# Second sort packed densely: 416 gathers of relation summed as 440 parts of chunk and tile

**Trace summary.** The page is one execution under the profiler, slowest core; times in us unless marked ns, Lnnn a source line. Parts: engine busy times, 40 slices in busy tenths (PEclk is TensorE's granted clock), DMA queues, the critical chain, the costliest instruction groups (busy, mean ns, idle before and its releaser), DMA issues.

```text
span 1853.3 us, 23050 instructions
## 1 busy us (share of the span) xinstructions
PE 1417.9 (77%) x6382; PEld 964.7 (52%) x6382; DVE 1178.7 (64%) x2881; ACT 606.5 (33%) x1757; POOL 1272.0 (69%) x1335
## 2 busy tenths in 40 slices
PE   5688467788888887699999956676677676677992
PEld 3344356555655555577785433443334333366992
DVE  6999767798788877786613034544444444477555
ACT  0699211156566654233333310000000000025435
POOL 0677677777777777778856457777777777714566
PEclk9899789989899998899999989879976867757996
DMA  4011233345544443302003573333333333305456
GB/s 99 7 33 34 74 105 107 105 119 134 135 122 117 116 116 106 106 12 67 1 1 102 142 229 105 105 106 105 105 105 105 105 105 105 105 23 154 149 157 184
DMA packets 110954, 185.82 MB, mean 100 GB/s; under 512 B 31578, under 2 KB 78125, under 8 KB 110701
## 3 DMA queue, kind: packets, MB, share of 16 engines
q0 software_dynamic: 56480, 134.58, 26.5%
q1 hardware_dynamic: 54349, 49.75, 9.4%
HBM read 152.80 MB, written 31.44 MB: 99 GB/s over the span
## 4 chain that ended last, share of the span: by engine, by line
POOL 37%; PE 30%; issue 14%; DVE 10%; DMA 8%; DVEq 0%; ACT 0%; POOLq 0%; SPq 0%; ACTq 0%
POOL gath L966 31%; PE ps L1012 6%; POOL slot_tab L779 6%; DMA gath<-y_tab,index_b 5%; PE ps L1466 5%; PE ps L1502 4%; PE ps L1451 4%; PE ps L1940 3%; PE ps L1951 3%; DMA gath<-h_tab,index_a 2%; DVE gath L1051 2%; DVE acc L1002 1%; DVE hot_c L696 1%; PE ps L1676 1%; DVE hot L990 1%
## 5 line engine op out<-in xcount | busy, mean ns | idle before, releaser
L1012 PE MATMUL ps<-gath,hot 128*125 128x260 f32 (+1 forms) x1808 | 601.2, 472 | 297.0 <-DVE gath L1051 104.0
L1012 PEld LDWEIGHTS ps<-gath,hot 128*125 128x125 f32 x1808 | 365.6, 222 | 490.1 <-DMA gath<-y_tab,index_b 197.8
L966 POOL DMA_INDIRECT gath<-h_tab,index_a x464 | 449.8, 969 | 141.9 <-issue 136.0
L966 POOL DMA_INDIRECT gath<-y_tab,index_b x440 | 417.3, 948 | 164.7 <-issue 120.1
L1002 DVE TENSOR_TENSOR acc<-acc,ps 125x257 f32 (+1 forms) x672 | 284.7, 424 | 317.5 <-PE ps L1012 280.1
L734 PE MATMUL ps<-hot_c,pay 125*128 125x440 f16 (+1 forms) x901 | 187.7, 358 | 30.2 <-ACT pay L717 27.5
L717 ACT ACTIVATE pay<-hot_r,plan_b 125x128 f16<-125x128 f16 x578 | 172.0, 387 | 0.0
L789 POOL DMA_INDIRECT slot_tab_b<-sent_word_b,sent_to_b x136 | 138.2, 1016 | 35.1 <-issue 35.1
L779 POOL DMA_INDIRECT slot_tab<-sent_word,sent_to x102 | 105.8, 1037 | 82.2 <-DVE sent_to L527 51.4
L734 PEld LDWEIGHTS ps<-hot_c,pay 125*128 125x128 f16 x901 | 86.2, 99 | 123.7 <-ACT pay L717 48.1
L1051 DVE TENSOR_TENSOR gath<-gath,ps 128x1024 f32<-128x1024 f32 x116 | 135.9, 1213 | 0.0
(11 more groups left out here) (366 smaller groups left out, 1950.3 us busy)
## 6 DMA issues: line engine op xcount, KB each, us to landing
y_tab<-ybuf SPq DMA_DIRECT2D x25, 448.0 KB
y_slots<-y_buf SPq DMA_DIRECT2D x64, 128.0 KB, 2.6
gath<-h_tab,index_a POOLq DMA_INDIRECT x464, 2.8
gath<-y_tab,index_b POOLq DMA_INDIRECT x440, 2.7
h_tab<-hbuf SPq DMA_DIRECT2D x25, 113.8 KB
xa<-in_x SPq DMA_DIRECT2D x1, 2800.0 KB
xa<-in_x SPq DMA_DIRECT2D x5, 560.0 KB
xn_tab<-acc SPq DMA_DIRECT2D x5, 560.0 KB
```

The lines of the kernel that those rows point to most:

```text
L966: p.indirect_dma_start(gath[:, ring(k) + s, 0:width], None, table, bass.IndirectOffsetOnAxis(ap=index[g][:, col:col + 1], axis=0)).then_in ...
L1012: ins = t.matmul(sum_p(g, q, width), hot[:, s, :], gath[:, s, 0:width], start=(e == 0), stop=(e == n - 1))
```

**Old kernel.**

- time, median of 3 runs (lowest, highest): 1849.53 us (1847.81, 1852.78)
- profiled execution: its time, its span: 1855.11 us, 1853.3 us
- busy: PE, DVE, POOL: 1417.9 us (77%), 1178.7 us (64%), 1272.0 us (69%)
- share of the chain that ended last: POOL gathers (both layers): 31%
- relation: last accumulation begins, lasts: 1630.68 us, 0.42 us
- granted TensorE clock, 1200 to 1300 and 1500 to 1550 us: 0.86, 0.66

**Reference program.**

```python
# x normed before; E = 53125 edges, four relations
for r in range(4):
    msgs = where(edge_type == r, x[src] @ rel_W[r], msgs)
agg = segment_sum(msgs, dst, num_segments=3125)
deg = segment_sum(ones, dst, num_segments=3125)      # at least 1
x = x + relu(x @ self_W + self_b + agg / deg)
```

**Change tried.** The sort of relation's edges no longer pads the tiles: 53125 edges fill 416 columns ("chunks"). A chunk that holds edges of several tiles is summed once for each, as a "part"; there are at most 416 + 24 = 440 parts. For each part, new operations find its chunk, its tile and which rows of the chunk belong to the tile, and spread the chunks' places into one column a part. Part q waits for chunk q's gather (its own chunk is that one or an earlier one), the last 24 parts for no gather. The ring has 33 slots; gather c waits until c - 33 + 25 parts are summed. TensorE reads the rows at an offset that it loads into registers, eight for each group. The one-hots lie elsewhere.

```diff
-TILES_B = (E + NT * 127) // 128
-GROUPS_B = (TILES_B + GRP - 1) // GRP
-COLS_B = GROUPS_B * GRP
+COLS_B = -(-E // 128)
+PARTS_B = COLS_B + NT - 1
+GROUPS_B = PARTS_B // GRP
 QUADS = GRP // 2
 DEEP = 3
 RING = DEEP * GRP
...
+    over_hot = Floor(nc, hot_at - 4 * RING * AW)
+    gath_b = over_hot.tile("gath_b", [128, RING_B, AW])
+    chunk_at = over_hot.tile("chunk_at", [1, PARTS_B], I32)
+    assert over_hot.at <= hot_at + 4 * RING * NP
...
+    def part_plan(v, n, first, last):
+        v.tensor_scalar(first_chunk[:, :], first, 1.0 / 128, -63.5 / 128, ALU.mult, ALU.add)
+        v.tensor_scalar(last_chunk[:, :], last, 1.0 / 128, -64.5 / 128, ALU.mult, ALU.add)
+        v.memset(part_rows[:, :, NT - 1:NT], 0.0).then_inc(vector_step, vn.up())
+        v.wait_ge(vector_step, vn.n)
+        v.tensor_scalar(first_chunk[:, :], first_chunk[:, :], BIG, BIG, ALU.add, ALU.subtract)
+        v.tensor_scalar(last_chunk[:, :], last_chunk[:, :], BIG, BIG, ALU.add, ALU.subtract)
+        v.tensor_copy(part_rows[:, 1, :], cnt[:, :]).then_inc(vector_step, vn.up())
+        v.wait_ge(vector_step, vn.n)
+        v.scalar_tensor_tensor(chunks[:, :], last_chunk[:, :], 1.0, first_chunk[:, :], ALU.add, ALU.subtract).then_inc(vector_step, vn.up())
+        v.wait_ge(vector_step, vn.n)
+        v.scalar_tensor_tensor(chunks[:, :], cnt[:, :], 0.0, chunks[:, :], ALU.is_gt, ALU.mult).then_inc(vector_step, vn.up())
+        v.wait_ge(vector_step, vn.n)
+        v.tensor_tensor_scan(ends[:, n, :], chunks[:, :], zeros_e[0:1, 0:NT], 0.0, ALU.add, ALU.add)
+        v.tensor_tensor(shift[:, 0:NT - 1], first_chunk[:, 1:], first_chunk[:, 0:NT - 1], ALU.subtract).then_inc(vector_step, vn.up())
+        v.wait_ge(vector_step, vn.n)
+        v.tensor_tensor(part_rows[:, 2, :], ends[:, n, :], chunks[:, :], ALU.subtract)
+        v.tensor_tensor(part_rows[:, 0, 0:NT - 1], chunks[:, 0:NT - 1], shift[:, 0:NT - 1], ALU.subtract).then_inc(parts_planned, 1)
...
-        v.scalar_tensor_tensor(local["b"][:, :], high, -128.0, high_s, ALU.mult, ALU.add).then_inc(vector_step, vn.up())
-        v.wait_ge(vector_step, vn.n)
-        v.tensor_scalar(local["b"][:, :], local["b"][:, :], -1.0, None, ALU.add).then_inc(slots_ready, 1)
+        v.scalar_tensor_tensor(local["b"][:, :], high, -128.0, high_s, ALU.mult, ALU.add).then_inc(slots_ready, 1)
...
+    def gather_chunk(p, c):
+        if c == GRP * TAIL:
+            p.wait_ge(tail_spread, words["b"])
+        if c >= RING:
+            p.wait_ge(s_gath[c % RING], chunk_filled(c - RING))
+        if c >= RING_B:
+            p.wait_ge(summed["b"], c - RING_B + NT)
+        p.indirect_dma_start(gath_b[:, c % RING_B, 0:D], None, y_tab,
+                             bass.IndirectOffsetOnAxis(ap=index["b"][:, c:c + 1], axis=0)
+                             ).then_inc(s_gath[c % RING], 16)
...
+    def part_hots(v, k):
+        if k >= DEEP:
+            v.wait_ge(summed["b"], GRP * (k - DEEP + 1))
+        at = local_p[:, k * GRP:(k + 1) * GRP]
+        v.tensor_tensor(hot_b[:, ring(k):ring(k) + GRP, :], iota_p[:, 1:NP + 1].unsqueeze(1).to_broadcast([128, GRP, NP]),
+                        at.unsqueeze(2).to_broadcast([128, GRP, NP]), ALU.is_equal).then_inc(rel_hot, 1)
...
+    rows_b = gath_b[:, :, :].rearrange("p s c -> p (s c)")
+
+    def sum_part(t, q, at):
+        ahead = len(sum_banks["b"])
+        if q >= ahead:
+            t.wait_ge(added["b"], q - ahead + 1)
+        t.matmul(sum_p("b", q, D + 1), hot_b[:, q % RING, :], rows_b[:, bass.ds(at, D + 1)], start=True, stop=True).then_inc(summed["b"], 1)
...
+    def part_matrices(v):
+        for k in range(4):
+            v.tensor_scalar(part_first[:, k:k + 1], row_f[:, :], float(PERM_N * k), None, ALU.add)
+        for j, col in enumerate((0, 3)):
+            v.tensor_scalar(part_reach[:, j, :], iota_c[0:NT, 0:PARTS_B], part_cols[:, col:col + 1], None, ALU.is_ge)
+        for j in range(2):
+            ins = v.tensor_scalar(part_m[:, j, :], ones[0:NT, :], part_cols[:, 1 + j:2 + j], None, ALU.mult)
+        ins.then_inc(parts_planned, 1)
+
+    part_bank = lambda j: ps[:, (6, 7, 1)[j], 0:PARTS_B]
+
+    def part_tensor(t):
+        t.wait_ge(parts_planned, 2)
+        for j, (m, reached) in enumerate(((0, 0), (1, 0), (1, 1))):
+            ins = t.matmul(part_bank(j), part_m[:, m, :], part_reach[:, reached, :], start=True, stop=True)
+        ins.then_inc(parts_spread, 1)
+
+    def part_vector(v):
+        v.wait_ge(parts_spread, 1)
+        v.tensor_tensor(chunk_of[:, :], iota_c[:, 0:PARTS_B], part_bank(0), ALU.subtract).then_inc(vector_step, vn.up())
+        v.wait_ge(vector_step, vn.n)
+        v.tensor_scalar(chunk_of[:, :], chunk_of[:, :], float(COLS_B - 1), None, ALU.min).then_inc(vector_step, vn.up())
+        v.wait_ge(vector_step, vn.n)
+        for k in range(4):
+            ins = v.tensor_scalar(perm[:, k, :], chunk_of[0:PERM_N, :], part_first[0:PERM_N, k:k + 1], None, ALU.is_equal)
+        ins.then_inc(chunks_known, 1)
+        v.tensor_scalar(chunk_turn[:, :], chunk_of[0:1, :], 1.0 / RING_B, -(RING_B - 1) / 2 / RING_B, ALU.mult, ALU.add)
+        v.scalar_tensor_tensor(bound[:, :], chunk_of[:, :], -128.0, part_bank(1), ALU.mult, ALU.add).then_inc(vector_step, vn.up())
+        v.wait_ge(vector_step, vn.n)
+        v.tensor_scalar(chunk_turn[:, :], chunk_turn[:, :], BIG, BIG, ALU.add, ALU.subtract)
+        v.tensor_scalar(inside[:, :], bound[:, :], row_f[:, 0:1], None, ALU.is_le).then_inc(vector_step, vn.up())
+        v.wait_ge(vector_step, vn.n)
+        v.scalar_tensor_tensor(chunk_turn[:, :], chunk_turn[:, :], -float(RING_B), chunk_of[0:1, :], ALU.mult, ALU.add)
+        v.scalar_tensor_tensor(bound[:, :], chunk_of[:, :], -128.0, part_bank(2), ALU.mult, ALU.add).then_inc(vector_step, vn.up())
+        v.wait_ge(vector_step, vn.n)
+        v.tensor_scalar(chunk_at[:, :], chunk_turn[:, :], float(AW), None, ALU.mult).then_inc(vector_step, vn.up())
+        v.wait_ge(vector_step, vn.n)
+        v.scalar_tensor_tensor(inside[:, :], bound[:, :], row_f[:, 0:1], inside[:, :], ALU.is_gt, ALU.mult).then_inc(vector_step, vn.up())
+        v.wait_ge(vector_step, vn.n)
+        v.wait_ge(local_spread, 1)
+        v.tensor_tensor(local_p[:, :], ps[:, 2, 0:PARTS_B], inside[:, :], ALU.mult).then_inc(vector_step, vn.up())
+        v.wait_ge(vector_step, vn.n)
+
     def table_pool(p):
         p.wait_ge(norm_ready, 6)
...
-        for k in range(GROUPS_B):
-            gather_group(p, k, y_tab, D, "b")
+        for c in range(COLS_B):
+            gather_chunk(p, c)
...
+    def spread_locals(t):
+        t.wait_ge(slots_ready, 3)
+        t.wait_ge(y_copied, NT)
+        for k in range(4):
+            ins = t.transpose(ps[0:PERM_N, 5, k * 128:(k + 1) * 128], local["b"][:, PERM_N * k:PERM_N * (k + 1)], ident[:, :])
+        ins.then_inc(local_turned, 1)
+        t.wait_ge(local_copied, 1)
+        t.wait_ge(chunks_known, 1)
+        for k in range(4):
+            ins = t.matmul(ps[:, 2, 0:PARTS_B], local_t[:, k, :], perm[:, k, :], start=(k == 0), stop=(k == 3))
+        ins.then_inc(local_spread, 1)
+
     def relation_tensor(t):
+        part_tensor(t)
+        spread_locals(t)
         t.wait_ge(pool_ready, ONES1)
...
+            at = offsets(ENG.PE, chunk_at, GRP * k, GRP, (RING_B - 1) * AW)
             for j in range(GRP):
-                t.wait_ge(s_gath[ring(k) + j], 16 * filled["b"](k, ring(k) + j))
-                sum_unit(t, "b", k, j, D + 1)
+                q = GRP * k + j
+                if q < COLS_B:
+                    t.wait_ge(s_gath[q % RING], chunk_filled(q))
+                sum_part(t, q, at[j])
```

More of the change, by code:

```diff
@@ L44 @@
 RING = DEEP * GRP
+RING_B = 33
 SORT_N = 17
@@ L67 @@
 U5 = 5
-SET_UNITS = {g: [(E + (i + 1) * U5 * (n - 1)) // n for i in range(NT // U5)] for g, n in (("a", PAIR), ("b", 128))}
+SET_UNITS = {"a": [(E + (i + 1) * U5 * (PAIR - 1)) // PAIR for i in range(NT // U5)]}
 SPANS = ((0, 112), (112, NP))
@@ L80 @@
 PSTEPS = EC // CHAINS
+PERM_N = COLS_B // 4
 H_SLOTS = NT + 4
@@ L105 @@
 W1B = 2 * D + D + 2
-assert GROUPS * GRP == COLS and COLS_B <= COLS and SORT_STEPS * SORT_N == EC and PSTEPS * CHAINS == EC
+assert GROUPS * GRP == COLS and COLS_B % GRP == 0 and PARTS_B % GRP == 0 and PARTS_B <= COLS and SORT_STEPS * SORT_N == EC and PSTEPS * CHAINS == EC
 assert 127 * AWAY < N and MOE_TURNS * MOE_BODY == MOE_TILES and LISTS[0] % Y_BODY == 0 and MOE_TILES % Y_BODY == 0 and B_END <= HEAD_PHASE and SCALE_PHASE + 2 == GROUPS
@@ L173, in build @@
     words = {"a": 1, "b": 2}
-    unit, units, cols = {"a": PAIR, "b": 128}, {"a": PAIRS, "b": COLS_B}, {"a": COLS, "b": COLS_B}
+    unit, units, cols = {"a": PAIR, "b": 128}, {"a": PAIRS, "b": PARTS_B}, {"a": COLS, "b": COLS_B}
     local = {g: base.tile(f"local_{g}", [128, cols[g]]) for g in "ab"}
@@ L178, in build @@
     hl_at = base.tile("hl_at", [1, PAIRS], I32)
+    part_cols = base.tile("part_cols", [NT, 4])
     hl_parts = base.tile("hl_parts", [NP, NT * 3 * HEADS], BF16)
@@ L215, in build @@
```

(107 more changed lines are left out.)

**Effect.** The kernel needs nearly the same time, 0.35% less.

The changed kernel takes 1843.77 us (median of 8 runs, 1840.39 to 1844.13), the kernel before 1849.62 us (median of 8, 1847.01 to 1852.78). The ratio is 0.9965, 95% interval [0.9954, 0.9975]: 6.5 us less by the ratio (4.6 to 8.5 by its interval), 5.85 us by the medians.

The account below looks back on a forecast made before the run. The prediction took relation to be paced by GpSimd's gathers: 30.1 us saved, against 24 us for three groups standing alone and 1.5 us of offset loads, about 5 us gained, giving 1844.5 us, range 1836 to 1854.

Parts of the forecast that it names:

- 24 gathers at 1.253 us, 30.1 us, all on the path: In relation, paced by GpSimd's gathers: removing 24 gathers at 1.253 us each saves 30.1 us, all on the path.
- The last three groups stand alone for 21 to 27 us: At relation's end: the last 24 parts, formerly hidden behind gathers, run serially and cost 21 to 27 us, mean 24.
- TensorE's eight offset loads, half a microsecond a group, 1.5 in all: In the last three groups: TensorE loads eight offsets per group behind the one-hots, estimated at 1.5 us in all.
- Planning delays only TensorE, by some 3 us: At relation's start: new planning operations run while gathers fill 33 slots, delaying only TensorE's start by some 3 us.
- Eight gathers of lead over the sums are enough: In relation's ring: gathers stay eight chunks, 10 us, ahead of the sums, so few stalls were expected.
- The way to a slower kernel, stalls of 0.6 us a group: In relation's first 25 groups: gathers stall about 0.6 us a group, 15 us in all, kernel 1859 us; chance of slower 0.15.
- The shorter sort gives nothing: Ahead of relation: sorting 416 columns for 440 runs beside attention's gathers and gains nothing.
- The stage ends near 1626 to 1627 us: Relation's end: the stage should end near 1626 to 1627 us, about 5 us earlier.

**Why the prediction came out as it did.**

The forecast was 1844.5 us (1836 to 1854) with 5 us gained; the measured time is 1843.77, with 5.85 gained. The main cause of the measured outcome: relation is paced by GpSimd's gathers, 24 of them are gone, and the 24 sums that used to hide behind them now stand alone at the end, at nearly the same price. 30 us saved, 25 given back: behind the last sum that waits for a gather the changed kernel needs 25.15 us more, TensorE and VectorE taking turns. With the number of gathers alone put back to 440 the changed kernel took 1850.83 us against 1851.06 of the kernel before (ratio 1.0002, interval 0.9991 to 1.0013), so the gathers carry the gain; with the last 24 sums left out of the changed kernel it took 1819.8 us, 31.3 below the kernel before instead of 5.85, so the sums take back 25.4 us.

- *24 gathers at 1.253 us, 30.1 us, all on the path.* Right. The kernel before without its last 24 columns was 29.5 us faster, and the new gathers keep 1.251 us each, 415 steps in 519.1 us.
- *The last three groups stand alone for 21 to 27 us, in the mean 24, since one-hots, matmuls and adds are serial; with the offset loads 25.5.* Right in sum: 25.15 us from the end of the last add whose part waits for a gather to the end of the last add of all.
- *TensorE's eight offset loads, half a microsecond a group, 1.5 in all.* This is the term that was mis-sized. The estimate was half of the 0.89 us that VectorE waits between its one-hots and its first add, a guess inside a bound. The kernel before had a row for the same load on VectorE, 0.60 us for eight registers; TensorE's took 0.59 us in each of 55 groups. From the start of the one-hots to the group's first matmul the kernel before took 1.24 us (1501.43 to 1502.67) and the changed one 1.98 (1595.57 to 1597.55), so a group's head grew by 0.74 us, 2.2 in all; the 0.15 us beside the load itself have no row. The rest of a group was then shorter than the mean of 8.0 taken for it: 25.15 / 3 - 0.74 = 7.6 us. The two misses, 0.7 up and 1.1 down, nearly cancelled, which is luck.
- *Planning delays only TensorE, by some 3 us.* Right: the first matmul begins 8.7 us after the first gather (1072.38 to 1081.09) instead of 5.4 (1076.89 to 1082.31), and no gather waits for it.
- *Eight gathers of lead over the sums are enough.* Right. Every gather behind the first has the ordinary 0.30 or 0.31 us of idle time ahead of it, also the 161 that name TensorE as their last releaser. The way to a slower kernel, stalls of 0.6 us a group, did not open.
- *The shorter sort gives nothing.* Not contradicted within what the runs resolve: with the dense sort but 440 gathers the ratio to the kernel before was 1.0002 [0.9991, 1.0013], which leaves room for 1.7 us. The traces hint at a microsecond or two: from attention's first gather to relation's are 872.7 to 875.2 us in four kernels with the narrow sort, 876.0 and 877.0 in two with the wide one, both of these in executions slower than their medians.
- *The stage ends near 1626 to 1627 us.* It ended at 1620.80 in the profiled execution, since relation began 4.5 us earlier there (1072.38 against 1076.89). Three further kernels with the same narrow sort began relation at 1076.1 to 1077.2 us, so no run repeats those 4.5 us; as a length the stage lost 5.8 us, from 554.2 to 548.4, where 4.6 were added up.

Of the 25 us in which the last 24 sums stand alone not all is work. In it TensorE is busy 63% and VectorE 54%, because each group's one-hots queue on VectorE behind the adds of the group before, and TensorE's offset load and first matmul follow only then. With the one-hots made a group ahead, so that TensorE's offset load and first matmul run beside VectorE's work, and nothing else changed, the stretch took 16.8 us in place of 25.15, and the kernel 1840.05 us, 11.0 below the kernel before.

**What to carry to other kernels.**

When a pacing engine is given fewer steps, look at what used to run in its shadow: price the part of it that outlasts the pace by its own serial cycle, heads of groups included, and not by the busy time of one engine. Here 24 steps of 1.25 us left and 24 steps of 1.05 us came to light.

A structure of groups that costs nothing while it waits for transfers costs its whole head, 2.7 to 3.3 us a group, once the transfers are done; have the last groups' inputs ready ahead. And where the kernel before already has a row of an operation that the change adds, price it from that row.

One pair of traces may differ by twice what the medians do. Compare each profiled execution's own time with its kernel's median (here one lay 5.5 us above it and one 1.4 below), compare the length of the stage that was changed, and take another kernel's trace to see whether a shift ahead of it comes back.

**What the runs showed of the hardware.**

A load of eight registers from the memory on the chip took 0.59 us on TensorE (median of 55, 587 to 600 ns) and 0.60 us on VectorE, 0.07 us a register. TensorE's stood between the end of the one-hots and the group's first matmul, and that head was 0.74 us longer than without it. In the paced part it cost nothing: the gathers kept 1.251 us each.

A gather of 128 rows cost GpSimd the same in both kernels: 1.253 us each with padded columns, 1.251 with dense ones. Of that 0.95 us is the instruction and 0.30 the gap behind it. The time from issue to landing, in the profile's median, is 2.7 us for 128 rows of 1 KB. The Trainium skill, in "DMA: Bandwidth & Descriptors", section "Anatomy of one DMA — SWDGE (gpsimd) path", fits 2.0 us and the bytes over 436 GB/s; worked out from that page, an estimate for 131072 bytes is 2.3 us. The trace's 2.7 us decides here.

The granted clock in the stretch behind the gathers was 0.80 with TensorE stopping at each group's head, busy 63%, and 0.98 with the one-hots made ahead, busy 84% (14.13 of 16.82 us). Over the gathers it was the other way: 0.80 at 65% busy, and 0.72 at 78% busy with the one-hots ahead. So these traces tie neither a busier nor a less busy TensorE to the higher clock, and no run tested it.
